# Shared down products of two blocks moved from between the stages to among the expert pairs, and fewer clears between the indirect scatters

## The diff under test

Three things change. First, the shared expert's down products of blocks 3 and 4 (four halves) leave the stretch between the stages; their eight tiles are now computed behind pairs, before blocks 5 to 7, so that 28 shared tasks instead of 20 stand behind pairs, one in about 3.9 pairs instead of one in 5. Block 3's hidden values stay in `h_odd`, so the first turned rows (`xt_early`, now six pairs) move to `picked` and `hot`, and pair 6 waits for the last block's row scatters. Second, TensorE's order between the stages changes: the down product of block 2 goes ahead of and behind the counts, and up products of blocks 3 and 4 move behind the tables; VectorE adds block 1's first half before the slots of block 7. Third, GpSimd clears after every second row scatter instead of after each, and after every fourth pair of result scatters instead of after each pair. The arithmetic stays the same.

```diff
--- before.py
+++ after.py
...
 R_ID, R_W, R_TO, R_BASE, ROW = D, D + TOPK, D + 2 * TOPK, D + 3 * TOPK, D + 3 * TOPK + 2
-GAP = 5
+GAP, FULL = 5, 3
 DVE_NORM = tuple(t for t in range(10, NT) if t % 4 in (2, 3))
...
 ROW_0 = DUMMY - TOPK * N_TOK
-EARLY, EARLY_PAIRS = 8, 8
+EARLY, EARLY_PAIRS, XT_EARLY = 8, 8, 6
 SEG_END = (EARLY, EARLY, 12, 16, 20, 24, 28, 30, 31, NT)
...
 ROWS_T, UP, DOWN = 1, 3, 5
-SHARED_STEP = {2 + 5 * i: i for i in range(8 * (NBLK - GAP) - TB)}
+LATE = [(i, s) for i in range(FULL, NBLK) for s in range(8) if i >= GAP or s >= 4][:-TB]
+SHARED_STEP = {1 + 27 * k // 7: task for k, task in enumerate(LATE)}
 
...
         prob_t = att[:, 2 * NCH * P:3 * NCH * P]
-        xt_early = h_odd[:, 0:2, :]
         xt_late = att[:, 0:1024].rearrange("p (r n) -> p r n", r=2)
...
         relu = [hot[:, :, :, :].rearrange("p t k e -> p (t k e)")[:, 0:256], x_n1[:, 0, :]]
+        xt_early = [picked[:, :, :, :].rearrange("p t k e -> p (t k e)")[:, 0:512],
+                    hot[:, :, :, :].rearrange("p t k e -> p (t k e)")[:, 256:768]]
         y_sb = [hid_0[:, i * 512:(i + 1) * 512] for i in range(4)] + [
...
         def xt(p):
-            return (xt_early if p < EARLY_PAIRS else xt_late)[:, p % 2, :]
+            return xt_early[p % 2] if p < XT_EARLY else xt_late[:, p % 2, :]
 
...
                 ).then_inc(s_sca[t // TB % 3], 16)
-                pause()
+                if i % 2:
+                    pause()
 
...
                         bounds_check=bound, oob_is_err=False).then_inc(s_ys[p % 8], 16)
-                pause()
+                if p % 4 == 3:
+                    pause()
 
...
                 act.wait_ge(s_up, 4 * i + s + 1)
-                if s == 0 and i == GAP:
-                    act.wait_ge(s_dn, 2 * GAP)
-                if s == 0 and i > GAP:
-                    act.wait_ge(s_dn2, 4 * (i - GAP))
+                if s == 0:
+                    act.wait_ge(s_dn2, 4 * (i - FULL))
                 h = h_late[:, s, :]
...
                 act.wait_ge(s_step, ROWS_T + p)
+                if p == XT_EARLY:
+                    act.wait_ge(s_sca[1], 16 * 24 * 3)
                 A.activation(xt(p), ps[:, p % 2, :], ACT.Copy).then_inc(s_xts, 1)
...
                 if t == 0:
-                    act.wait_ge(s_dn, 2 * GAP)
+                    act.wait_ge(s_dn2, 4)
                 if t >= 3:
...
                     save_out(p - 2)
-                if p in SHARED_STEP and SHARED_STEP[p] % 8 < 4:
-                    hidden_late(GAP + SHARED_STEP[p] // 8, SHARED_STEP[p] % 8)
+                if p in SHARED_STEP and SHARED_STEP[p][1] < 4:
+                    hidden_late(*SHARED_STEP[p])
                 if p in PART_LOAD:
...
             def add_late(t):
-                dve.wait_ge(s_dn2, t - TB * GAP + 1)
+                dve.wait_ge(s_dn2, t - TB * FULL + 1)
                 V.scalar_tensor_tensor(x_all[:, t, :], ps[:, 5, t % 2 * D:(t % 2 + 1) * D], tanh_g[:, 1:2], x_all[:, t, :],
...
             router_select(7)
+            add_shared(1, 0)
             router_slots(7)
             router_weights(7)
-            add_shared(1, 0)
             add_shared(1, 1)
...
             V.tensor_scalar(row_i[:], tile_key[0:1, :], -1.0, None, ALU.add).then_inc(s_row, 1)
-            for i in range(2, GAP):
-                add_shared(i, 0)
-                add_shared(i, 1)
+            add_shared(2, 0)
+            add_shared(2, 1)
 
...
                     pick_rows(p // 2)
-                if p in SHARED_STEP and SHARED_STEP[p] % 8 >= 4:
-                    add_late(TB * (GAP + SHARED_STEP[p] // 8) + SHARED_STEP[p] % 4)
+                if p in SHARED_STEP and SHARED_STEP[p][1] >= 4:
+                    add_late(TB * SHARED_STEP[p][0] + SHARED_STEP[p][1] - 4)
                 for step in (2, 1, 0):
...
                     pe.wait_ge(s_h, t + TB)
-                if t > TB * GAP:
-                    pe.wait_ge(s_acc2, t - TB * GAP)
+                if t > TB * FULL:
+                    pe.wait_ge(s_acc2, t - TB * FULL)
+                h = h_odd if t // TB == FULL else h_late
                 for s in range(4):
-                    ins = M(ps[:, 5, t % 2 * D:(t % 2 + 1) * D], h_late[:, s, t % TB * P:(t % TB + 1) * P], down_sh[:, s, :],
+                    ins = M(ps[:, 5, t % 2 * D:(t % 2 + 1) * D], h[:, s, t % TB * P:(t % TB + 1) * P], down_sh[:, s, :],
                             start=s == 0, stop=s == 3, skip_group_check=True)
...
             down(1, 1)
+            down(2, 0)
             pe.wait_ge(s_slot, NBLK)
...
             M(ps[:, 4, 32:32 + NE], ones_bf[:], live, start=True, stop=True, skip_group_check=True).then_inc(s_cnt, 1)
-            up(3, 0)
-            up(3, 1)
+            down(2, 1)
             pe.wait_ge(s_til, 1)
...
             ins.then_inc(s_cum, 1)
-            up(3, 2)
-            up(3, 3)
+            up(3, 0)
+            up(3, 1)
             for a, (_, n) in enumerate(TABLES):
...
             ins.then_inc(s_tab, 1)
+            up(3, 2)
+            up(3, 3)
             for s in range(4):
                 up(4, s)
-            for i in range(2, GAP):
-                down(i, 0)
-                down(i, 1)
             pe.wait_ge(s_row, 1)
...
                 if p < 2:
-                    pe.wait_ge(s_acc, 2 * GAP - 1 + p)
+                    pe.wait_ge(s_acc, 2 * FULL - 1 + p)
                 else:
...
                 if p in SHARED_STEP:
-                    i, s = GAP + SHARED_STEP[p] // 8, SHARED_STEP[p] % 8
+                    i, s = SHARED_STEP[p]
                     if s < 4:
...
                     else:
```

## What the kernel has to compute

```python
x = x + tanh(g_xattn) * cross_attention(layernorm(x), ctx, mask)
n = layernorm(x)
scores = sigmoid(n @ gate_w.T)
idx = top 6 of (scores + e_bias), among the experts of the best 4 of 8 groups
w = 2.5 * scores[idx] / scores[idx].sum()
moe = sum over k of w[k] * (relu(n @ up_w[idx[k]].T) ** 2) @ down_w[idx[k]].T
shared = (relu(n @ shared_up_w.T) ** 2) @ shared_down_w.T
x = x + tanh(g_ffn) * (moe + shared)
```

## The kernel as it stood

| | before |
|---|---|
| time, median of 3 | 786.05 us |
| the profiled execution's own time | 785.42 us |
| its span | 783.2 us |
| TensorE busy | 713.1 us, 91% |
| GpSimd (POOL) busy | 585.5 us, 75% |
| VectorE (DVE) busy | 515.0 us, 66% |
| ScalarE (ACT) busy | 440.5 us, 56% |
| granted TensorE clock, mean of the span | 0.98 |
| DMA, mean over the span | 179 GB/s |

### One profiled run, no edit

One profiled execution on the slowest core, in us unless ns is written; L12 is line 12 of the kernel. 1 busy time (PEld: TensorE's weight loads), 2 busy tenths in 40 slices (PEclk: granted clock), 3 DMA queues, 4 the chain that ended last, 5 costly groups with the idle time before them and its releaser, 6 DMA issues.

```text
span 783.2 us, 17916 instructions
## 1 busy us (share of the span) xinstructions
PE 713.1 (91%) x5420; PEld 602.6 (77%) x5420; DVE 515.0 (66%) x1744; ACT 440.5 (56%) x1331; POOL 585.5 (75%) x781
## 2 busy tenths in 40 slices
PE   5969899999999999989989999999989999979867
PEld 4858788888888787855747888899878888768745
DVE  0765667777877787875451365665578888775773
ACT  1266566686868686845322466655657466645510
POOL 1246243888888888888888688888888888888883
PEclk9999999999999999999989999999999999998987
DMA  8900000252222222525568366666789999988854
GB/s 298 353 22 3 1 3 8 89 194 89 86 91 81 95 81 89 196 88 219 184 202 271 127 202 203 187 189 184 218 304 340 343 319 330 320 292 290 267 177 142
DMA packets 77662, 140.54 MB, mean 179 GB/s; under 512 B 13686, under 2 KB 60033, under 8 KB 77056
## 3 DMA queue, kind: packets, MB, share of 16 engines
q1 hardware_dynamic: 50896, 63.26, 26.3%
q0 software_dynamic: 19968, 52.34, 18.1%
q10 hardware_dynamic: 6704, 23.80, 9.2%
HBM read 73.80 MB, written 69.73 MB: 183 GB/s over the span
## 4 chain that ended last, share of the span: by engine, by line
PE 43%; POOL 21%; DVE 14%; issue 8%; DVEq 5%; ACT 4%; DMA 3%; ACTq 1%; POOLq 0%; SPq 0%
POOL token_parts L453 18%; PE ps L1178 5%; PE ps L1242 5%; PE ps L1392 5%; PE ps L1377 4%; PE ps L1254 4%; PE ps L1189 4%; PE ps L1079 4%; POOL bias_o L424 3%; PE ps L1165 2%; PE ps L1365 2%; PE ps L1129 2%; DMA picked<-in_mask 2%; DVE nmax L729 2%; ACT att L509 2%
## 5 line engine op out<-in xcount | busy, mean ns | idle before, releaser
L430 POOL DMA_INDIRECT routed_rows<-x_n,slots x120 | 123.3, 1028 | 30.0 <-issue 19.2
L453 POOL DMA_INDIRECT token_parts<-hid,place x112 | 112.7, 1006 | 32.8 <-issue 25.5
L1392 PE MATMUL ps<-big,att 128*128 x448 | 120.9, 393 | 15.4 <-ACT hot L626 5.0
L602 ACT ACTIVATE att<-ps 128x512 f32<-128x512 f32 x104 | 62.1, 597 | 108.0 <-PE ps L1365 93.1
L424 POOL MEMSET bias_o<- 128x320 bf16 x304 | 119.0, 391 | 0.1
L1377 PEld LDWEIGHTS ps<-att 128*128 128x128 f32 x832 | 110.1, 193 | 5.5
L1377 PE MATMUL ps<-att 128*128 128x128 f32 x832 | 110.5, 276 | 0.0
L1392 PEld LDWEIGHTS ps<-big,att 128*128 128x128 f32 x448 | 78.7, 192 | 37.1 <-issue 30.6
L615 ACT ACTIVATE att<-big 128x256 f32 x224 | 80.1, 408 | 1.6 <-issue 0.8
L509 ACT ACTIVATE att<-ps,nmax 128x154 f32<-128x154 f32 x176 | 65.8, 405 | 17.7 <-DVE nmax L729 17.7
L1178 PE MATMUL ps<-att,big 128*64 128x128 f32 x1024 | 65.5, 278 | 6.8 <-DVE x_all L743 6.5
(11 more groups left out here) (245 smaller groups left out, 1482.5 us busy)
## 6 DMA issues: line engine op xcount, KB each, us to landing
mid<-routed_rows SPq DMA_DIRECT2D x224, 138.0 KB
big<-token_parts ACTq DMA_DIRECT2D x19, 768.0 KB, 6.7
x_n<-token_parts ACTq DMA_DIRECT2D x9, 768.0 KB, 6.2
routed_rows<-pad_row SPq DMA_DIRECT2D x1, 4416.0 KB, 22.0
routed_rows<-pad_row SPq DMA_DIRECT2D x32, 138.0 KB, 3.0
big<-in_x SPq DMA_DIRECT2D x4, 1024.0 KB, 16.7
big<-in_w_moe SPq DMA_DIRECT2D x2, 2048.0 KB, 9.0
big<-in_w_moe SPq DMA_DIRECT2D x1, 4096.0 KB, 14.2
```

The source lines that it names most:

```text
L430: nc.gpsimd.indirect_dma_start(rows, bass.IndirectOffsetOnAxis(ap=slots[:, t, k:k + 1], axis=0), normed(t), None).then_inc(s_sca[t // TB % ...
L453: nc.gpsimd.indirect_dma_start(parts, bass.IndirectOffsetOnAxis(ap=place[:, p // 2 % 8, p % 2 * 2 + j:p % 2 * 2 + j + 1], axis=0), y_sb[p ...
L1392: ins = M(ps[:, 6 + p % 2, j * D:(j + 1) * D], h_t[:, p % 2, j * P:(j + 1) * P], w_exp[:, bass.ds(e, 1), 256:512].rearrange("p a n -> p (a ...
```

## Timing with the edit

The edit saved 2.1% of the run time.

The kernel now takes 770.5 us, the median of 10 runs (766.5 to 783.2), against 786.3 us for the kernel before in 10 runs beside them. The ratio is 0.979, with a 95% interval of 0.977 to 0.981, so the change takes off about 16 us. Ratios compare fast runs alone, while medians are over all runs: one of these ten was slow, and three of the ten with only the clears changed. A second set of runs of the same kernel, on the chip where the experiments ran, gave 772.9 us against 787.0 and a ratio of 0.984 (0.980 to 0.988), so 14 us off in median and 12.6 by the ratio. The forecast was 766 us, range 756 to 778.

The account below looks back on a forecast made before the run. TensorE was taken to bound the start and early pairs, GpSimd from about 534 us, with DMA near its limit late. GpSimd's gain of 8 + 20 = 28 us, less 7 to 10 for mutual waits, gave 20 less: 766 us, range 756 to 778.

Parts of the forecast that it names:

- The start of the pairs: Between the stages: padding writes and the first load's landing gate, so pairs start near 426 us, 13 earlier.
- The row scatters: Row scatters lose a clear on every other one, about 0.24 us each, so the last ends some 8 us earlier.
- the sum: GpSimd alone gains 8 + 20 = 28 us; TensorE needs 302 us of pairs from 426, 2.7 us a pair.
- The early pairs: Early pairs bound by TensorE, a pair about 2.27 us and a shared task 1.72; GpSimd the chain from about 534 us.
- The loss to mutual waits: Over the pairs: with three limits close together, some 7 to 10 us of the 28 are lost.
- GpSimd's 28 us: GpSimd's gain alone: 8 us from row scatters plus 20 us from 84 fewer clears at the result scatters.
- the forecast's price: Result scatters: about 0.24 us for each clear, so 84 clears less are 20 us in all.
- 2.64 a pair: Result scatters: GpSimd's time for a pair with fewer clears, 2.58 + 0.06 = 2.64 us, down from 2.82.
- The way it could have gone wrong: Without clears, indirect writes crowd row and part loads; pairs stall 0.25 us each, 28 us, about 792 us; slower: chance 0.06.

## Afterwards

### Why the prediction was right

**The main cause.** GpSimd's clears paced the pairs, and most of them are gone. With the fewer clears alone the kernel took 775.0 us against 786.7, which by the ratio (0.983) is worth 13.4 us. With the earlier products alone, all clears kept, it took 779.6, worth 6.4. With both it took 770.5 and 772.9 us in two sets (ratios 0.979 and 0.984, worth 16 and 12.6 us). So the moved products add about 3 us to the clears' gain or nothing; the runs can't tell which. In the traces the first result scatter starts at 439.2 us instead of 449.0, and the first 48 pairs take 130.8 us instead of 136.2. The next 48 take 138.4 instead of 139.3. The last 16 take 2.3 us less, and the end behind the last scatter takes 5.7 us more. Beside the kernel with only the clears changed, the first scatter is 8.8 us earlier, but about 6 us of that are lost again in longer pairs and a longer end.

**The start of the pairs.** The prediction said that the padding writes and the first load would gate it at about 426 us, 13 us earlier than before. TensorE turned the first rows at 425.0 and 426.1 us in two profiles, after 6 to 7 us of idling for that load. This step was right.

**What the start is worth.** The forecast stopped at the start of the rows. The first result leaves only 9.8 us earlier: from first rows to first result it took 9.9 us before and takes 13.0 to 14.7 now. TensorE idled before the first rows, and the granted clock was 0.79 and 0.72 over 425 to 440 us in two profiles. Four turns took 1.08 us instead of 0.60, at the lower level of the clock (1.2 instead of 2.4 GHz). With eight unread products in the idle stretch the clock stayed at 1.00 and the way to the first result took 11.6 us. The Trainium skill, "TensorE: Matmul & The Clock Gate", section "What's actually happening", says that the array's clock is set by how busy it was lately; this trace agrees. The time didn't profit, 772.8 against 772.9 us. What is left, 11.6 against 9.9 us, is about one shared product of 1.9 us: one now stands behind the second pair and so ahead of the first result, where before the first stood behind the third pair. That this is the reason is argued, not shown.

**The row scatters.** They were to end 8 us earlier, and these 8 us were a term of the sum. The last one started at 432.0 and 433.0 us in two profiles instead of 441.7, so 9 to 10. But they set the first result neither before nor after: GpSimd waited 5.9 us for it before, and 4.8 and 6.3 us now. The term had the right size for another reason, TensorE's earlier start. The shorter row scatters matter only as far as they let GpSimd follow: with all clears kept, the last row scatter at 440.0 did set the first result at 441.5, so they are worth some 2 us.

**The early pairs.** The prediction called them bound by TensorE at about 2.6 us a pair and put GpSimd on the chain only from 534 us. But result scatters were 2.82 us a pair from 452 us on, and the first 48 pairs took 2.84 each; TensorE only ran ahead of them. So the clears paced this stretch too, and here their cut paid. The sum had TensorE at 2.7 us a pair as the next limit, and it was: 130.8 / 48 = 2.73. With all the clears put back it is 2.83 again. The size was right, the place not.

**The loss to mutual waits.** The forecast took 20 of GpSimd's 28 us, leaving 7 to 10 for waits between three near limits. The measured gain is 16 us, and 14 in the second set, so the loss was 12 to 14; this term was too small. It was a round figure worked out from no row, so that the time came out inside the range is in part luck. Most of the loss has two places, pairs 48 to 96 and the end. Pairs 48 to 96 gained only 0.9 us, although 36 of their 48 clears were gone, 8.6 us of GpSimd's own time by the forecast's price. Before, GpSimd had no gap above 0.35 us in them: its own work took the 139.3 us, 2.90 a pair and not 2.82, since 13 of the 96 scatters took over 1.1 us instead of 0.98. Now its own work is 133 to 134 us and not the 127 of 2.64 a pair, and results that come late add 4.7 us in one profile and 6.2 in the other. TensorE waits for routed rows there, 5.5 us under DMA queues filled to 0.95, and is also nearly full itself. With the reads of finished parts halved, these waits were gone and the 48 pairs took 134.1 us. With the shared expert of the last two blocks left out, pairs 64 to 96 fell from 92.0 to 87.9 us, with the DMA share at 0.98 to 0.99 and 342 to 344 GB/s. In both runs GpSimd didn't wait for results any more, so what they uncovered 4 to 5 us lower is GpSimd's own work. The stretch also varies by itself: with unread products ahead of the pairs as the only change it took 135.4 us in one profile and 139.6 in another. The Trainium skill, "DMA: Bandwidth & Descriptors", section "Where 436 GB/s comes from", puts the HBM side's limit at about 358 GB/s for a core. No window of the late stretch read here goes over 346 GB/s, and no fortieth of any run over 354, which lies under it. That the skill's limit is the one met here isn't shown by a run.

**The end.** This part was missing in the forecast. Behind the last pair TensorE has four down products of the last block to make. It waits 4.1 us for VectorE's add, and then two or three of them take 3.78 us instead of 1.99, at half the clock. The kernel before had the same wait and the same two slow products, but its last ended at 770.8 us, beside GpSimd's last scatters, which ran until 770.2, so that they cost next to nothing. Now GpSimd is done at 752, and the sum of the parts waits for the last down product until 761. The tail grew from 14.0 to 19.7 us. With the four products left out it was 15.3 us and hung on the reload of the last parts; the time of that run, 771.0 us, was not clearly below the 772.9 of its neighbour, so that their worth in the time is not settled.

**The way it could have gone wrong.** Fewer clears might have crowded the row loads and cost 0.25 us a pair, for a time of 792 us; that figure takes 22 us of gain for granted, which the prediction works out nowhere. TensorE's products did wait longer for routed rows, 12.2 us instead of 3.4 over the whole kernel, of which 6.7 are the first two loads. But the late pace stayed at 2.88 to 2.90 us a pair and didn't get worse, and the kernel with only the clears changed is 1.7% faster than before.

### What to carry to other kernels

Where three engines are within some 5% of one another, a cut on one of them is worth only its distance to the next; work out that next limit for each stage, in time per pair, before adding up what was cut. Take an engine's price from the stage in question: GpSimd's scatter cost 0.99 us in the early pairs and 1.03 to 1.06 in the late ones. Ask in each stage whether the engine waits at all; where GpSimd waited for no result, it was the limit, however full TensorE and the DMA engines were. Work that lies for free beside a slow engine at the end of a kernel comes onto the path as soon as that engine is faster. And an earlier start behind an idle stretch of TensorE begins at half its clock, so count from the first result and not from the first instruction.

### What the runs showed that was not expected

Eight products of 128 x 512 in float32 took 7.03 us, so 0.88 us for each; each shows as two matmuls in the trace. Sixteen therefore overfilled a gap of 7.3 us.

The pace can stay while what sets it changes. Pairs 48 to 96 took 139.3 us in the kernel before, 140.7 with only the products moved and 138.4 to 139.3 in the changed one. In the first two GpSimd hardly waited for results, with 48 clears each; in the changed one it has 12 clears and late results in their place.

GpSimd's result scatters get longer beside one kind of VectorE instruction, the first addition of a finished tile's parts (two inputs and an output of 128 x 768 in SBUF, 0.96 us). In the changed kernel's second profile the 39 scatters that overlap one of the 28 additions took 1.16 us on average, the other 185 took 0.99; in all ten profiles every scatter over 1.24 us, up to 1.76, overlaps one. No run takes the additions away, so that they are the reason isn't shown. Halving the reads didn't shorten these scatters (1.20 us).
